# LightGCN scores on one core: a new order of loads, embeddings copied by ACT, column sums of two pairs added on DVE, item features used behind aggregation 6

### Which function is being tuned?

```python
# R: 2048 users x 750 items, float32; H = 64
d_u = clip(1.0 + R.sum(axis=1), 1e-08) ** (-0.5)
d_i = clip(1.0 + R.sum(axis=0), 1e-08) ** (-0.5)
item_feats = item_feature_matrix @ feat_w + feat_b
fu = d_u[:, None] * user_emb
fi = d_i[:, None] * item_feats
support_u = d_u[:, None] * (fu + R @ fi)
support_i = d_i[:, None] * (fi + R.T @ fu)
user_out = support_u @ gcn_w + gcn_b
item_out = support_i @ gcn_w + gcn_b
return user_out @ item_out.T
```

### What does the change do?

The loads come in another order: the first half of weights and embeddings ahead of tile 1, the small constants behind tile 3, and the item features behind tile 15. ACT copies the embedded users from PSUM, between its row sums; DVE did. DVE adds pair sums two by two, so that TensorE takes the column sums of pairs 0 to 5 in three steps and not in six. GpSimd forms the users' own part `Q` of tiles 0 to 3, between pairs 2 and 3; DVE did, with four instructions, after its last pair sum. The inverse roots and the scaled embeddings of tiles 14 and 15 are formed tile by tile. TensorE starts the aggregations directly behind the embeddings, transposes the users' own part of pairs 0 and 1 ahead of aggregation 3, and takes the features behind aggregation 6 and their transposes behind tile 15. The warm-up has 1280 columns of float32 instead of 5120 of bfloat16, and the feature bias takes one product instead of two.

```diff
@@ -66,7 +67,7 @@
         WET = sb("WET", [P, P + PAIRS * P])
         WD, ET = WET[:, 0:P], WET[:, P:].rearrange("p (j n) -> p j n", j=PAIRS)
         FT = sb("FT", [P, ITEMS])
-        zeros = sb("zeros", [P, 1], mybir.dt.bfloat16)
+        zeros = sb("zeros", [P, 1])
         ones = sb("ones", [P, ONE])
         FW = sb("FW", [P, H + 1])
         EW = sb("EW", [P, PAIRS, 2, H])
@@ -103,7 +104,8 @@
         s_RT = [sem(f"s_RT{j}") for j in range(PAIRS)]
         s_fw_mm, s_fw, s_EW_mm, s_EW = (sem(f"s_{n}") for n in ("fw_mm", "fw", "EW_mm", "EW"))
         s_rsum, s_rdeg, s_du, s_duEW = (sem(f"s_{n}") for n in ("rsum", "rdeg", "du", "duEW"))
-        s_sdeg, s_bS, s_Q, s_QP = (sem(f"s_{n}") for n in ("sdeg", "bS", "Q", "QP"))
+        s_sdeg, s_bS, s_Q = (sem(f"s_{n}") for n in ("sdeg", "bS", "Q"))
+        s_quad = sem("s_quad")
         s_part, s_cs_mm, s_csum, s_cdeg = (sem(f"s_{n}") for n in ("part", "cs_mm", "csum", "cdeg"))
         s_spread, s_duEW_last, s_XN = sem("s_spread"), sem("s_duEW_last"), sem("s_XN")
         s_di, s_DI, s_Z = sem("s_di"), sem("s_DI"), sem("s_Z")
@@ -128,15 +130,15 @@
                 sp.dma_start(R[:, t, :], R_dram[:, t, :]).then_inc(s_R[t], 16)
 
             load(0)
+            sp.dma_start(WET[:, 0:half], weights_emb_T[:, 0:half]).then_inc(s_ET[0], 16)
             load(1)
-            sp.dma_start(WET[:, 0:half], weights_emb_T[:, 0:half]).then_inc(s_ET[0], 16)
             sp.dma_start(WET[:, half:], weights_emb_T[:, half:]).then_inc(s_ET[1], 16)
-            sp.dma_start(S[:, :], small).then_inc(s_small, 16)
             load(2)
             load(3)
-            sp.dma_start(FT[:, :], item_feat_T).then_inc(s_feat, 16)
+            sp.dma_start(S[:, :], small).then_inc(s_small, 16)
             for t in range(4, TILES):
                 load(t)
+            sp.dma_start(FT[:, :], item_feat_T).then_inc(s_feat, 16)
             sp.dma_start(spread[:, :], item_places).then_inc(s_spread, 16)
             for j in range(PAIRS):
                 sp.dma_start(RT[:, j, :, :, :], ratings_T[j]).then_inc(s_RT[j], 16)
@@ -168,12 +170,26 @@
 
         @block.scalar
         def _(act):
-            for t in range(TILES):
+            def row_sums(t):
                 act.wait_ge(s_R[t], 16)
                 if t >= 8:
                     act.wait_ge(s_rsum, t - 7)
                 nc.scalar.activation(Y[:, t % 8 * ITEMS:(t % 8 + 1) * ITEMS], R[:, t, :], ACT.Identity,
                                      accum_out=rsum[:, t:t + 1]).then_inc(s_rsum, 1)
+
+            def embedded(k):
+                act.wait_ge(s_EW_mm, k + 1)
+                nc.scalar.copy(EW[:, 4 * k:4 * k + 4, :, :],
+                               PB[B_U[k]][:, :].rearrange("p (j s h) -> p j s h", s=2, h=H)).then_inc(s_EW, 1)
+
+            row_sums(0)
+            row_sums(1)
+            embedded(0)
+            row_sums(2)
+            row_sums(3)
+            embedded(1)
+            for t in range(4, TILES):
+                row_sums(t)
 
             act.wait_ge(s_X, 1)
             act.wait_ge(s_fw, 1)
@@ -192,7 +208,7 @@
                 nc.scalar.activation(scores_out(j, x, 0), PB[SLOTS[n % 3][0]][:, 0:HALF], ACT.Copy,
                                      scale=du[:, 2 * j:2 * j + 1]).then_inc(s_Y[0], 1)
 
-            act.wait_ge(s_du, PAIRS)
+            act.wait_ge(s_du, PAIRS + 1)
             act.wait_ge(s_rsum, TILES)
             propagated(0)
             act.wait_ge(s_V3, 1)
@@ -225,12 +241,14 @@
             nc.gpsimd.memset(half_neg[:, :], -0.5).then_inc(s_half, 1)
             pool.wait_ge(s_half, 1)
 
-            def inverse_roots(j):
-                both = slice(2 * j, 2 * j + 2)
-                pool.wait_ge(s_rsum, 2 * j + 2)
-                nc.gpsimd.tensor_scalar(rdeg[:, both], rsum[:, both], 1.0, FLOOR, ALU.add, ALU.max).then_inc(s_rdeg, 1)
-                pool.wait_ge(s_rdeg, j + 1)
-                nc.gpsimd.tensor_tensor(du[:, both], rdeg[:, both], half_neg[:, 0:2], ALU.pow).then_inc(s_du, 1)
+            def inverse_roots(n, first, k):
+
+                tiles = slice(first, first + k)
+                pool.wait_ge(s_rsum, first + k)
+                nc.gpsimd.tensor_scalar(rdeg[:, tiles], rsum[:, tiles], 1.0, FLOOR,
+                                        ALU.add, ALU.max).then_inc(s_rdeg, 1)
+                pool.wait_ge(s_rdeg, n + 1)
+                nc.gpsimd.tensor_tensor(du[:, tiles], rdeg[:, tiles], half_neg[:, 0:k], ALU.pow).then_inc(s_du, 1)
 
             def scaled(j):
                 both = slice(2 * j, 2 * j + 2)
@@ -239,10 +257,10 @@
                 nc.gpsimd.tensor_tensor(duEW[:, both, :], EW[:, j, :, :], du[:, both].unsqueeze(2)
                                         .to_broadcast([P, 2, H]), ALU.mult).then_inc(s_duEW, 1)
 
-            def degrees_scaled(n):
-
-                tiles = slice(8 * n, 8 * n + 8)
-                pool.wait_ge(s_du, 4 * n + 4)
+            def degrees_scaled(first, k, parts):
+
+                tiles = slice(first, first + k)
+                pool.wait_ge(s_du, parts)
                 nc.gpsimd.tensor_tensor(sdeg[:, tiles], rdeg[:, tiles], du[:, tiles], ALU.mult).then_inc(s_sdeg, 1)
 
             def biased(n, first, k):
@@ -253,26 +271,29 @@
                                         ALU.mult).then_inc(s_bS, 1)
                 pool.wait_ge(s_bS, n + 1)
                 nc.gpsimd.tensor_tensor(Q[:, tiles, :], bS[:, tiles, :], duEW[:, tiles, :],
-                                        ALU.add).then_inc(s_QP, 1)
-
-            for j in range(4):
-                inverse_roots(j)
+                                        ALU.add).then_inc(s_Q, 1)
+
+            for j in range(3):
+                inverse_roots(j, 2 * j, 2)
                 scaled(j)
-            degrees_scaled(0)
-            for j in range(4, PAIRS - 1):
-                inverse_roots(j)
+            degrees_scaled(0, 4, 2)
+            pool.wait_ge(s_small, 16)
+            pool.wait_ge(s_sdeg, 1)
+            pool.wait_ge(s_duEW, 2)
+            biased(0, 0, 4)
+            for j in range(3, PAIRS - 1):
+                inverse_roots(j, 2 * j, 2)
                 scaled(j)
-            inverse_roots(PAIRS - 1)
+            inverse_roots(PAIRS - 1, TILES - 2, 1)
+            inverse_roots(PAIRS, TILES - 1, 1)
             pool.wait_ge(s_cdeg, 1)
             nc.gpsimd.tensor_tensor(di[:, :], cdeg[:, :], half_neg[:, 0:CH], ALU.pow).then_inc(s_di, 1)
-            degrees_scaled(1)
-            pool.wait_ge(s_small, 16)
-            pool.wait_ge(s_sdeg, 1)
+            degrees_scaled(4, 12, PAIRS + 1)
+            pool.wait_ge(s_sdeg, 2)
             pool.wait_ge(s_duEW, PAIRS - 1)
-            biased(0, 4, 4)
-            pool.wait_ge(s_sdeg, 2)
-            pool.wait_ge(s_duEW_last, 1)
-            biased(1, 8, 8)
+            biased(1, 4, 4)
+            pool.wait_ge(s_duEW_last, 2)
+            biased(2, 8, 8)
 
         @block.vector
         def _(dve):
@@ -285,14 +306,38 @@
                 nc.vector.reduce_sum(part(j), R[:, 2 * j:2 * j + 2, :].rearrange("p t i -> p i t"),
                                      AX.X).then_inc(s_part, 1)
 
+            def added(n):
+
+                dve.wait_ge(s_part, 2 * n + 2)
+                nc.vector.tensor_tensor(part(2 * n), part(2 * n), part(2 * n + 1), ALU.add).then_inc(s_quad, 1)
+
             pair_sum(0)
-            for k in range(2):
-                dve.wait_ge(s_EW_mm, k + 1)
-                nc.vector.tensor_copy(EW[:, 4 * k:4 * k + 4, :, :],
-                                      PB[B_U[k]][:, :].rearrange("p (j s h) -> p j s h", s=2, h=H)).then_inc(s_EW, 1)
+            pair_sum(1)
             dve.wait_ge(s_fw_mm, 1)
             nc.vector.tensor_copy(FW[:, :], PB[B_X][:, 0:H + 1]).then_inc(s_fw, 1)
-            pair_sum(1)
+            added(0)
+            pair_sum(2)
+            pair_sum(3)
+            added(1)
+            pair_sum(4)
+            pair_sum(5)
+            added(2)
+            pair_sum(6)
+
+            def scaled_last(n):
+                t = TILES - 2 + n
+                dve.wait_ge(s_du, PAIRS + n)
+                dve.wait_ge(s_EW, 2)
+                nc.vector.tensor_scalar(duEW[:, t, :], EW[:, PAIRS - 1, n, :], du[:, t:t + 1], None,
+                                        ALU.mult).then_inc(s_duEW_last, 1)
+
+            scaled_last(0)
+            dve.wait_ge(s_cs_mm, 1)
+            nc.vector.transpose(csum[:, :, :].rearrange("p k q -> p (k q)"),
+                                PB[B_CS][:, 0:CH * ONE]).then_inc(s_csum, 1)
+            dve.wait_ge(s_csum, 1)
+            nc.vector.tensor_scalar(cdeg[:, :], csum[:, :, 0], 1.0, FLOOR, ALU.add, ALU.max).then_inc(s_cdeg, 1)
+            scaled_last(1)
             dve.wait_ge(s_X_mm, 1)
             dve.wait_ge(s_fw, 1)
             items = PB[B_X][:, 0:HALF]
@@ -300,26 +345,6 @@
                                     bass.AP(items.tensor, items.offset,
```

(95 more changed lines are left out.)

### What does the profiler show before the change?

How to read it: one execution, slowest core, us unless ns; L and a number is a source line. 1 busy time by engine, 2 the same in 40 slices (tenths; PEclk the granted TensorE clock), 3 DMA queues, 4 the chain that set the end, 5 groups by cost and what they waited for, 6 DMA issues and landing times.

```text
span 56.0 us, 1079 instructions
## 1 busy us (share of the span) xinstructions
PE 49.7 (89%) x403; PEld 27.4 (49%) x403; DVE 28.5 (51%) x42; ACT 28.0 (50%) x57; POOL 15.8 (28%) x35
## 2 busy tenths in 40 slices
PE   3998699999999999999999999999999999996000
PEld 1331698743342334434798465646645774961000
DVE  0005613895999999242299440295009708419100
ACT  4429009389999996540007530494039618439100
POOL 2000602444687668079996000000000000000000
PEclk9999999999999999999999999999999999999995
DMA  0799999999999999999999999987990599598991
GB/s 0 171 404 325 372 384 409 409 409 407 396 394 409 396 414 397 434 421 426 421 426 421 420 414 417 422 352 321 411 394 17 230 403 407 210 403 304 376 372 49
DMA packets 6052, 19.84 MB, mean 354 GB/s; under 512 B 800, under 2 KB 1696, under 8 KB 6048
## 3 DMA queue, kind: packets, MB, share of 16 engines
q1 hardware_dynamic: 5904, 19.59, 88.9%
q10 hardware_dynamic: 144, 0.19, 0.9%
HBM read 13.64 MB, written 6.14 MB: 353 GB/s over the span
## 4 chain that ended last, share of the span: by engine, by line
PE 79%; DMA 8%; DVE 3%; SPq 1%; issue 1%
PE PB L382 20%; PE PB L452 20%; PE PB L469 18%; DMA WET<-weights_emb_T 8%; PE PB L391 7%; PE PB L362 7%; DVE Y L349 3%; PE PB L436 3%; SPq L128 1%; PE PB L424 1%; PE PB L408 1%; PE PB L368 1%; PE PB L415 1%; PE PB L371 0%
## 5 line engine op out<-in xcount | busy, mean ns | idle before, releaser
L175 ACT ACTIVATE Y<-R 128x750 f32<-128x750 f32 x16 | 13.3, 829 | 7.3 <-DMA R<-ratings 6.8
L349 DVE TENSOR_SCALAR Y<-PB,du 128x375 f32<-128x375 f32 x16 | 9.7, 609 | 11.5 <-PE PB L469 11.3
L285 DVE TENSOR_REDUCE Y<-R 128x750 f32<-128x1500 f32 x7 | 11.6, 1708 | 3.9 <-DMA R<-ratings 3.9
L382 PE MATMUL PB<-R,duEW 128*64 128x375 f32 x64 | 11.9, 490 | 0.0
L452 PE MATMUL PB<-RT,Z 128*64 128x128 f32 (+1 forms) x144 | 11.5, 311 | 0.0
L192 ACT ACTIVATE Y<-PB,du 128x375 f32<-128x375 f32 x16 | 9.2, 573 | 3.2 <-PE PB L469 2.5
L452 PEld LDWEIGHTS PB<-RT,Z 128*64 128x64 f32 x144 | 8.5, 137 | 2.0 <-issue 0.3
L186 ACT COPY U<-PB 128x128 f32<-128x128 f32 (+1 forms) x6 | 1.8, 301 | 12.7 <-PE PB L452 12.7
L469 PE MATMUL PB<-Vo,U 64*128 64x375 f32 x32 | 6.8, 501 | 0.0
L469 PE MATMUL PB<-Vs,U 64*128 64x375 f32 x32 | 6.5, 482 | 0.0
L382 PEld LDWEIGHTS PB<-R,duEW 128*64 128x64 f32 x64 | 3.9, 135 | 5.1 <-issue 5.1
(11 more groups left out here) (41 smaller groups left out, 26.4 us busy)
## 6 DMA issues: line engine op xcount, KB each, us to landing
RT<-ratings_T SPq DMA_DIRECT2D x8, 768.0 KB, 17.0
R<-ratings SPq DMA_DIRECT2D x16, 375.0 KB, 8.3
scores<-Y SPq DMA_DIRECT2D x6, 750.0 KB, 4.4
scores<-Y SPq DMA_DIRECT2D x5, 187.5 KB, 3.4
FT<-item_feat_T SPq DMA_DIRECT2D x1, 375.0 KB, 6.4
scores<-Y SPq DMA_DIRECT2D x1, 375.0 KB, 2.4
WET<-weights_emb_T SPq DMA_DIRECT2D x1, 320.0 KB, 4.4
WET<-weights_emb_T SPq DMA_DIRECT2D x1, 256.0 KB, 4.6
```

Of the source, the lines that this page charges most:

```text
L175: nc.scalar.activation(Y[:, t % 8 * ITEMS:(t % 8 + 1) * ITEMS], R[:, t, :], ACT.Identity, accum_out=rsum[:, t:t + 1]).then_inc(s_rsum, 1)
L285: nc.vector.reduce_sum(part(j), R[:, 2 * j:2 * j + 2, :].rearrange("p t i -> p i t"), AX.X).then_inc(s_part, 1)
L349: nc.vector.tensor_scalar(scores_out(j, x, 1), PB[SLOTS[n % 3][1]][:, 0:HALF], du[:, 2 * j + 1:2 * j + 2], None, ALU.mult).then_inc(s_Y[1], 1)
L382: last = nc.tensor.matmul(PB[B_G][H * b:H * b + H, 0:HALF], duEW[:, t, :], R[:, t, b * HALF:(b + 1) * HALF], start=(t == 0), stop=(t == TI ...
```

### How fast was the old version?

| what | before |
|---|---|
| median of 3 runs (lowest to highest) | 58.28 us (57.74 to 58.33) |
| the profiled execution's own time; its span | 58.13 us; 56.0 us |
| busy TensorE, DVE, ACT, GpSimd | 49.7, 28.5, 28.0, 15.8 us |
| TensorE's work in the chain of waits | 79% of the span |
| first product of embeddings starts (waits for its load, L362) | 6.12 us |
| the last column sums end | 24.20 us |
| transposes of the users' own part of pairs 0 and 1 (L436) | 0.37 us |
| propagation 0 starts (L452) | 28.03 us |
| GpSimd: `sdeg` L246; `bS` of four tiles L251 | 0.20; 0.61 us |
| column sums of tile 14, pair 6 and tile 15 together (L391) | 1.14 us |
| mean granted clock of TensorE | 0.987 |

### What was predicted before the run?

TensorE was taken to bound the kernel; some 2.2 us saved would be lost to waits for GpSimd. Column sums ending at 23.8 plus 4.57 us put propagation 0 at 28.4, about 0.3 later: 58.5 us, range 57.6 to 59.2.

### Faster or slower?

Change in run time: +3.7%.

| | before | after |
|---|---|---|
| median of 4 runs (lowest to highest) | 58.21 us (57.74 to 58.33) | 60.03 us (59.79 to 60.45) |
| ratio, 95% interval | 1 | 1.0368 [1.0321, 1.0415] |
| the profiled execution; its span | 58.13; 56.0 us | 59.79; 57.7 us |
| TensorE's waits ahead of aggregations (its matmuls) | 0.0 us | 3.9 us |
| last column sums end | 24.20 us | 24.48 us |

A forecast was written before the change was run, and what follows sets the result against it.

The forecast's parts named there:

- The forecast of 58.5 us: Whole kernel: 58.5 us, range 57.6 to 59.2; chances 0.22 faster by over 1%, 0.53 within 1%, 0.25 slower.
- TensorE bounds the stage, and the question is when propagation 0 starts: From the first embedding product on, TensorE's chain has no gap; propagation 0 starts at 28.4 us, about 0.3 later.
- Aggregations will wait for the scaled embeddings: Ahead of aggregations 2 and 3, TensorE waits some 1.2 and 1.0 us for GpSimd, which also takes the bias block.
- A pair costs GpSimd 1.49 us: GpSimd's scaled embeddings: pair 2 ready at about 14.1 us, pairs 3, 4 and 5 at 17.35, 18.9 and 20.45.
- The three column sums saved, 3 x 0.47 us, and the earlier start: On TensorE, three fewer column sums and embedding products from about 5.3 us instead of 6.1: together some 2.2 us, if ungated.
- The stretch behind the column sums grows from 3.83 to 4.57 us: Before propagation 0: features, 0.63 us, and transposes, 0.48, are added and 0.37 of the users' own part goes.
- Everything behind propagation 0 moves along: After propagation 0, everything shifts with its start, about 0.3 us later than before.
- The strongest way to the other side: GpSimd overlaps the bias block with waits, pairs 3 to 5 keep pace: sums end at 22.9, time 57.7 us; no separate chance.

### Why was the prediction wrong?

The main cause of the loss is GpSimd. It delivers the scaled embeddings of a pair, without which TensorE can't aggregate that pair, and the change made it late in two ways: it put a block of three instructions between pairs 2 and 3 (0.20 + 0.61 + 0.73 us; only the first was GpSimd's before, behind pair 3), and it put three additions of 128x750 with both inputs in SBUF on DVE, each of which held up the GpSimd instruction beside it. With the second input of the additions in PSUM the time was 59.29 us and with the block taken off GpSimd as well 58.81, where the changed kernel beside them took 60.38 and the kernel before 57.89: 1.57 of 2.49 us. Of these, 1.09 are the held-up instructions (the traces show 0.65 of it ahead of propagation 0), and 0.48 the block, a step whose two intervals (1.0163 to 1.0321 and 1.0094 to 1.0269 of the kernel before) overlap; the traces bear it out, with pair 3's embeddings ready at 15.80 us for 17.71. The 0.9 us that are left lie behind the last eviction, and their cause is not shown.

Point by point:

- **The forecast of 58.5 us.** Measured were 60.03 us. Of the difference, some 0.65 us lie ahead of propagation 0 and 0.7 us behind it, and the next points tell which steps they come from.
- **TensorE bounds the stage, and the question is when propagation 0 starts.** Right as a question. A start at 28.4 us was forecast, 0.3 later than before; it started 1.0 us later (29.05 for 28.03), and the last eviction ended 1.2 us later.
- **Aggregations will wait for the scaled embeddings, since the block of three GpSimd instructions sits in the middle of GpSimd's pairs.** Right as a mechanism: waits of 1.2 and 1.0 us ahead of aggregations 2 and 3 were forecast; the trace has 0.33 and 1.53, and 1.47 more ahead of aggregation 1, which was not forecast.
- **A pair costs GpSimd 1.49 us, so pairs 3, 4 and 5 are ready at 17.35, 18.9 and 20.45.** Here the prediction failed. The durations were taken from a kernel in which DVE did reductions of one SBUF tensor at that time. Measured: 17.55, 19.12 and 21.48, although pair 2 was ready at 13.70 and not at the 14.1 forecast. From pair 2 to pair 5 the forecast had 6.35 us and the trace 7.78, and 1.36 of the 1.43 us between them are two held-up instructions. Pair 3 would have been ready by 17.0 had its first instruction taken 0.22 and not 0.79 us; pair 5's power took 1.50 for 0.71. Aggregation 5 started at 21.53 and not at 20.8, and nothing behind it could make that good. The new additions were left out of GpSimd's account: their cost to it was put at nothing, and it was 1.87 us in the changed kernel's first trace.
- **The three column sums saved, 3 x 0.47 us, and the earlier start.** Both are there, the embeddings' products starting at 5.33 us for 6.12, and both were turned into waits: TensorE idled 3.9 us ahead of its aggregations, where before it idled 0.0. The earlier start helps only the first half of the embeddings' products; with the order of the first loads alone changed the second half waited 1.57 us for its load.
- **The stretch behind the column sums grows from 3.83 to 4.57 us.** Right: 4.57 (24.48 to 29.05). The features cost there what was forecast. But bringing them forward with GpSimd still late gained nothing (60.51 us), as their load then delayed the tiles; with the own part off GpSimd the time went from 59.57 to 58.60 us, with intervals that still overlap.
- **Everything behind propagation 0 moves along.** Wrong by 0.7 us of span: 0.16 between the start of propagation 0 and the last eviction (24.20 for 24.04), and 0.52 behind that. From the last eviction to the end of the span it was 3.93 and 3.89 us in two traces of the kernel before and 4.45 and 4.50 in two of the changed one, 4.3 to 5.1 in the variants. No store was changed. With both causes on GpSimd taken away, propagation 0 started when it did before and the kernel still took 0.9 us more, about what its 4.77 us behind the last eviction add. The traces narrow this down. In both traces of the kernel before and both of the changed one nearly all DMA engines are busy until 2.7 us behind the last eviction; before, the traffic then ends within 0.2 us, while in the changed kernel a share of 0.07, one engine of 16, goes on for 0.8 us more. So it is not the stores as a whole that are late but what one or two engines carry, and why they are stays open: the order of the first loads alone gave 4.1 us, in a comparison that settled nothing.
- **The strongest way to the other side, GpSimd keeping the row sums' pace.** It did not come. Where it was brought about on purpose (own part back on DVE, sums in PSUM), the column sums ended at 22.8 us (forecast: 22.9), and the time was still 58.81 and not 57.7: behind the sums 5.09 us and not 4.57 went by until propagation 0, as the users' transposes were back there, and the end came late as told above.

GpSimd's stretching agrees with a rule of the Trainium skill. Its page "GPSIMD Engine Reference", section "Specifications", says that GpSimd's SBUF interfaces are shared with the vector engine and that it contends with DVE instructions that have two SBUF inputs (or use both ports for speed). The traces agree: beside an addition with two SBUF inputs 0.79 for 0.22, 0.91 for 0.40 and 1.50 for 0.71 us, beside one with an input in PSUM 0.22, 0.40 and 0.71.

### What carries over to other kernels?

Before an instruction is moved onto the engine that feeds the bounding one, count that engine's load per tile against the pace of the tiles: here GpSimd had 1.5 of 1.9 us used, so a block of 1.7 us could not be made good within four pairs. Before work is added to DVE beside a GpSimd that matters, look where its inputs lie: here a DVE addition with two SBUF inputs cost GpSimd nearly all that was left of the addition when the GpSimd instruction began, and with one input moved to PSUM it cost nothing. Work that is saved on TensorE ahead of a late feeder becomes a wait, so it is the feeder's time that tells what the saving is worth.

### What did the runs show of the hardware that was not expected?

- A GpSimd instruction that began beside a DVE addition of 128x750 with two SBUF inputs grew by what was left of the addition, less some 0.14 us, whatever its own size. With 0.37, 0.65, 0.71 and 0.93 us left it grew by 0.23 (0.22 to 0.45), 0.51 (0.40 to 0.91), 0.57 (0.22 to 0.79) and 0.79 us (0.71 to 1.50). The other way round it is the same: an addition of 0.94 us that began with 0.30 and 0.42 us of a GpSimd instruction to go took 1.09 and 1.21 us. These are traces of the changed kernel and of the one with the users' own part back on DVE.
- A DVE reduction over four tiles (128x3000 in, 128x750 out, innermost stride 750 elements) took 5.3 us, one over two tiles (128x1500) 1.72: 1.8 and 1.1 ns for each element read in a lane. The Trainium skill, page "VectorE: DVE Perf Modes", section "The perf-mode tier table (the rule you actually need)", gives the reduction a single rate, 1x; the two rates measured here differ, and the measurement decides.
- TensorE's clock can fall to half after such waits. In the second trace of the changed kernel TensorE had stood idle for 1.6 us ahead of aggregation 1; the granted clock was then 0.65 in 12 to 14 us and 0.50 in 14 to 16, that is 1.2 of 2.4 GHz, and the 16 matmuls of aggregations 1 and 2 took 4.43 us. In its first trace, after a wait of 1.5 us, the clock stayed at 1.00. Here it cost nothing, as GpSimd was the later one: aggregation 3 started at 17.96 us, 0.05 behind its embeddings. The stretches, with start and end, length, busy time of TensorE (PE), of its weight loads, of DVE, ACT and GpSimd, granted clock, DMA share and GB/s:

```profile
12.00:14.00 2.00, 1.67 (x6) 0.68 (x8) 2.00 (x3) 1.89 (x5) 1.55 (x4) 0.65 1.04 416
14.00:16.00 2.00, 2.00 (x10) 0.75 (x8) 1.97 (x2) 1.93 (x5) 1.71 (x5) 0.50 1.03 399
16.00:18.00 2.00, 1.65 (x18) 0.51 (x14) 2.00 (x2) 1.90 (x5) 1.75 (x4) 1.00 1.03 402
```

- The embeddings' products took 3.75 us in the first trace of the kernel before and 2.02 in the second, both with a granted clock of 1.00 in their stretch. Propagation 0 started only 0.45 us apart, as TensorE waited for landings and sums in the faster one.
